# Attention scores and the product with the values on four 64 by 64 tiles, and the output's product behind the fourth transposes

**Profiler page.** One profiled execution on the slowest core, in us unless ns is written; L12 is line 12 of the kernel. 1 busy time (PEld: TensorE's weight loads), 2 busy tenths in 40 slices (PEclk: granted clock), 3 DMA queues, 4 the chain that ended last, 5 costly groups with the idle time before them and its releaser, 6 DMA issues. The chain is left out here.

```text
span 2574.2 us, 65045 instructions
## 1 busy us (share of the span) xinstructions
PE 2488.4 (97%) x17808; PEld 1997.2 (78%) x17808; DVE 1698.3 (66%) x6293; ACT 1655.0 (64%) x4561; POOL 1468.7 (57%) x1446
## 2 busy tenths in 40 slices
PE   8979999999999999999999999999999999994998
PEld 6767777777877777778777777777878777773997
DVE  3336667676676766766666676677766767664775
ACT  3337666676666666666666666666666666663664
POOL 1225666666666666666666666666666666662122
PEclk9989999999999999999999999999999999997999
DMA  8624111111111111111111111111111111111342
GB/s 264 227 93 131 49 50 51 43 42 39 49 49 46 44 47 45 48 45 42 47 44 45 44 45 41 44 44 40 41 32 43 45 42 41 42 57 71 115 172 71
DMA packets 119967, 165.41 MB, mean 64 GB/s; under 512 B 55574, under 2 KB 69910, under 8 KB 117742
## 3 DMA queue, kind: packets, MB, share of 16 engines
q1 hardware_dynamic: 106350, 142.77, 18.6%
q0 software_dynamic: 6656, 11.93, 1.3%
q10 hardware_dynamic: 6912, 10.10, 1.1%
HBM read 115.83 MB, written 58.03 MB: 68 GB/s over the span
## 5 line engine op out<-in xcount | busy, mean ns | idle before, releaser
L1346 POOL TENSOR_SCALAR prob<-prob,inv_total 128x333 f32<-128x333 f32 x512 | 598.2, 1176 | 615.5 <-DVE inv_total L1086 615.5
L1080 DVE CUSTOM_DVE_ANT_0 masked<-score,mask_add 128x333 f32<-128x333 f32 x1024 | 476.1, 503 | 521.4 <-PE score L779 507.2
L964 ACT ACTIVATE prob<-masked,low 128x333 f32<-128x333 f32 x1024 | 576.4, 564 | 251.7 <-DVE low L1080 251.7
L971 ACT ACTIVATE prob_t<-prt 128x384 f32<-128x384 f32 x1024 | 474.3, 492 | 92.5 <-PE prt L803 89.9
L803 PE MATMUL prt<-consts,prob 128*128 128x128 f32 x3072 | 466.0, 274 | 6.5 <-POOL prob L1346 5.5
L817 PE MATMUL proj<-prob_t,v_s 128*64 128x256 f32 (+1 forms) x3072 | 388.6, 388 | 0.6 <-ACT prob_t L971 0.6
L803 PEld LDWEIGHTS prt<-consts,prob 128*128 128x128 f32 x3072 | 355.9, 141 | 27.6 <-issue 8.2
L779 PE MATMUL score<-k_s,q_s 64*128 64x333 f32 x2048 | 364.4, 468 | 0.0
L817 PEld LDWEIGHTS proj<-prob_t,v_s 128*64 128x64 f32 (+1 forms) x3072 | 198.0, 136 | 191.9 <-issue 117.2
L1320 POOL TENSOR_SCALAR mask_add<-mask_in 128x1024 bf16<-128x1024 uint8 x256 | 274.0, 1070 | 21.6
L1091 DVE TENSOR_SCALAR prob<-prob,inv_total 128x333 f32<-128x333 f32 x512 | 271.4, 530 | 18.2
(11 more groups left out here) (215 smaller groups left out, 5707.8 us busy)
## 6 DMA issues: line engine op xcount, KB each, us to landing
mask_in<-in_mask SPq DMA_DIRECT2D x128, 256.0 KB, 2.7
v_s<-gv_dram SPq DMA_DIRECT2D x64, 154.0 KB
k_s<-gk_dram SPq DMA_DIRECT2D x256, 38.5 KB, 1.8
gk_dram<-wi_first ACTq DMA_DIRECT2D x40, 231.0 KB, 4.1
slots_dram<-row SPq DMA_DIRECT2D x16, 514.0 KB, 6.7
slots_in<-slots_dram SPq DMA_DIRECT2D x8, 1028.0 KB, 5.6
gv_dram<-wo_first SPq DMA_DIRECT2D x16, 512.0 KB
x_t_in<-in_x_t SPq DMA_DIRECT2D x32, 256.0 KB, 2.6
```

Source lines behind the costliest of these rows:

```text
L964: act.activation(prob[:, m, 0:NK], masked[:, m, :], ACT.Exp, bias=low[:, c:c + 1], scale=-1.0, accum_out=total[:, c:c + 1]).then_inc(prob_ ...
L971: act.activation(prob_t[:, i, :, t * P:t * P + P], prt[m % 2][:, 0:PW].rearrange("p (k q) -> p k q", k=3), ACT.Copy).then_inc(prob_t_ready, 1)
L1080: dve.tensor_tensor_reduce(masked[:, m, :], score[m][:, 0:NK], mask_add[:, c % (4 * RING), :], -SCALE, 3e38, ALU.add, ALU.min, low[:, c:c ...
L1346: pool.tensor_scalar(prob[:, m, 0:NK], prob[:, m, 0:NK], inv_total[:, c:c + 1], None, ALU.mult).then_inc(pool_weighted, 1)
```

**Starting point.**

| | before |
|---|---|
| time, median of 3 runs | 2576.64 us (2576.52 to 2577.27) |
| profiled execution: its time, its span | 2576.09 us, 2574.2 us |
| TensorE matmul, weight load busy | 2488.4 us (97%), 1997.2 us (78%) |
| VectorE, ScalarE, GpSimd busy | 1698.3 us (66%), 1655.0 us (64%), 1468.7 us (57%) |
| granted TensorE clock, mean | 0.988 of full speed |
| scores, product with the values: matmul busy | 364.4 us, 388.6 us |

**Reference program.**

```python
def _L0_xattn_ref(queries, keys, values, attention_mask, key_grid, value_grid, Wq, bq, Wk, bk, ...):
    ...
    k = keys @ Wk.T + bk
    gk = key_grid @ Wgk.T + bgk
    k_new = jnp.concatenate([k, gk], axis=1)            # 333 keys
    k_new = k_new.reshape(b_s, -1, H, D_K).transpose(0, 2, 3, 1)
    ...
    att = jnp.einsum('bhqd,bhdk->bhqk', q, k_new) * scale
    att_k = jnp.where(attention_mask, -jnp.inf, att[..., :nk])
    att = jnp.concatenate([att_k, att[..., nk:]], axis=-1)
    att = jax.nn.softmax(att, axis=-1)
    out = jnp.einsum('bhqk,bhkd->bhqd', att, v_new)
    out = out.transpose(0, 2, 1, 3).reshape(b_s, nq, H * D_V)
    return out @ Wo.T + bo
```

**Patch.** Each score matmul (64 rows, 128 columns) becomes two of 64 by 64, so that four tiles are in use; `stand` issues an increment of a semaphore on TensorE. The product with the values has its rows halved as well: the upper 64 rows of each key tile are summed into `proj`, the lower 64 into `prt[1]`, and the third key tile is taken with all 128 rows, the rest of `v_s` being set to zero once. ScalarE copies the second part to `o_part`, VectorE adds the two into `o_sum`, and the rounded half and the rest of the output are taken from `o_sum`. The queries' product waits for `o_summed` in place of `o_ready`, and the second transposes wait for `o_copied`. The output's product moves from behind the third transposes to behind the fourth; ScalarE's and VectorE's instructions for it move accordingly.

```diff
@@ -496,6 +496,8 @@
         total = sb("total", [P, STEPS])
         inv_total = sb("inv_total", [P, STEPS])
         prob_t = sb("prob_t", [P, 2, 3, S])
+        o_part = sb("o_part", [P, S])
+        o_sum = sb("o_sum", [P, S])
         o_t = split("o_t", [P, S])
 
         z2 = z
@@ -559,7 +561,8 @@
         prob_ready, inv_ready = sem("prob_ready"), sem("inv_ready")
         dve_weighted, pool_weighted = sem("dve_weighted"), sem("pool_weighted")
         prt_full, prob_t_ready = sem("prt_full"), sem("prob_t_ready")
-        out_full, o_rounded, o_ready = sem("out_full"), sem("o_rounded"), sem("o_ready")
+        out_full, o_copied, o_summed = sem("out_full"), sem("o_copied"), sem("o_summed")
+        o_rounded, o_ready = sem("o_rounded"), sem("o_ready")
         o_proj_full, o_proj_free = sem("o_proj_full"), sem("o_proj_free")
 
         var_ready, rstd_ready, x2_ready = sem("var_ready"), sem("rstd_ready"), sem("x2_ready")
@@ -572,6 +575,7 @@
         scatter_ready, token_ready = sem("scatter_ready"), sem("token_ready")
         dve_chain, dve_router_chain = sem("dve_chain"), sem("dve_router_chain")
         dve_stood, pool_stood, sp_stood = sem("dve_stood"), sem("pool_stood"), sem("sp_stood")
+        pe_stood = sem("pe_stood")
 
         block = ctx.enter_context(nc.Block())
 
@@ -622,8 +626,6 @@
 
             def zero_slots(n):
 
-                if n == 0:
-                    sp.wait_ge(pool_zeros, 1)
                 slot_rows = slots_dram.rearrange("(n p t) c -> n p (t c)", p=P, t=TT)
                 for i in range(n * ZEROED // 4, (n + 1) * ZEROED // 4):
                     sp.dma_start(slot_rows[i], flat(row)).then_inc(slots_zeroed, 16)
@@ -697,6 +699,7 @@
                 sp.wait_ge(weights.gk_stored[i], 16 * len(range(i, n_gk, OUTS)))
             for i in range(VOUTS):
                 sp.wait_ge(weights.gv_stored[i], 16 * len(range(i, n_gv, VOUTS)))
+            sp.wait_ge(pool_zeros, 1)
             periods(sp, period)
 
         @block.tensor
@@ -776,11 +779,17 @@
                                 clear(p - 1, PAIRS - 1, m)
                             else:
                                 clear(p, j - 1, m)
-                        pe.matmul(score[m][:, 0:NK], q_s[half(i), j % RING, t * P:t * P + P],
-                                  k_s[half(i), j % RING, :], start=True, stop=True).then_inc(score_full, 1)
+                    stand(pe, pe_stood)
+                    for c in range(2):
+                        for i in range(2):
+                            mm = pe.matmul(score[2 * t + i][half(c), 0:NK],
+                                           q_s[half(i), j % RING, t * P + c * DK:t * P + c * DK + DK],
+                                           k_s[half(i), j % RING, :], start=True, stop=True)
+                            if c == 1:
+                                mm.then_inc(score_full, 1)
 
             def queries(b, j):
-                wait(pe, o_ready, PAIRS * b + j - 1)
+                wait(pe, o_summed, PAIRS * b + j - 1)
                 pe.wait_ge(k_ready, PAIRS * b + j + 1)
                 multiply(proj[:, 0:S], part(wq, slice(j * P, j * P + P)), x1_t, KC).then_inc(q_full, 1)
 
@@ -798,6 +807,8 @@
             def transposes(p, j, m):
                 s = STEPS * p + 4 * j + m
                 wait(pe, prob_t_ready, s - 1)
+                if m == 1:
+                    wait(pe, o_copied, PAIRS * p + j)
                 pe.wait_ge(dve_weighted if m % 2 else pool_weighted, STEPS // 2 * p + 2 * j + m // 2 + 1)
                 for k in range(3):
                     mm = pe.transpose(prt[m % 2][:, k * P:k * P + P], prob[:, m, k * P:k * P + P], ident)
@@ -810,12 +821,13 @@
                     pe.wait_ge(gv_loaded[1 if j else 0], 16 * b + 16)
                 pe.wait_ge(prob_t_ready, STEPS * b + 4 * j + 4)
                 pe.wait_ge(k_ready, min(PAIRS * b + j + 3, PAIRS * B) if isinstance(b, int) else PAIRS * b + j + 3)
+                stand(pe, pe_stood)
                 for k in range(3):
-                    rows = KT_TILES[k]
                     for i in range(2):
                         h = 2 * j + i
-                        mm = pe.matmul(proj[half(i), S:2 * S], v_s[0:rows, k, h * DK:h * DK + DK],
-                                       prob_t[0:rows, i, k, :], start=(k == 0), stop=(k == 2))
+                        for r, ps in enumerate((proj[:, S:2 * S], prt[1][:, 0:S])):
+                            mm = pe.matmul(ps[half(i), :], v_s[half(r), k, h * DK:h * DK + DK],
+                                           prob_t[half(r), i, k, :], start=(k == 0), stop=(k == 2))
                 mm.then_inc(out_full, 1)
 
             def output(b, j):
@@ -922,16 +934,16 @@
                         queries(p + 1, 0)
                     if attend:
                         transposes(p, j, 2)
-                    if j == 0 and route:
-                        output(p - 1, PAIRS - 1)
-                    if j > 0 and attend:
-                        output(p, j - 1)
                     if j < PAIRS - 2 and attend:
                         keys(p, j + 2)
                     if j >= PAIRS - 2 and front:
                         keys(p + 1, j - PAIRS + 2)
                     if attend:
                         transposes(p, j, 3)
+                    if j == 0 and route:
+                        output(p - 1, PAIRS - 1)
+                    if j > 0 and attend:
+                        output(p, j - 1)
 
             pe.wait_ge(pool_zeros, 2)
             pe.wait_ge(dve_zeros, 1)
@@ -972,9 +984,14 @@
                                prt[m % 2][:, 0:PW].rearrange("p (k q) -> p k q", k=3), ACT.Copy
                                ).then_inc(prob_t_ready, 1)
 
+            def copy_output(b, j):
+                act.wait_ge(out_full, PAIRS * b + j + 1)
+                wait(act, o_summed, PAIRS * b + j)
+                act.activation(o_part[:, :], prt[1][:, 0:S], ACT.Copy).then_inc(o_copied, 1)
+
             def round_output(b, j):
-                act.wait_ge(out_full, PAIRS * b + j + 1)
-                act.activation(o_t[0][:, :], proj[:, S:2 * S], ACT.Copy).then_inc(o_rounded, 1)
+                act.wait_ge(o_summed, PAIRS * b + j + 1)
+                act.activation(o_t[0][:, :], o_sum[:, :], ACT.Copy).then_inc(o_rounded, 1)
 
             def round_x1(n):
                 act.wait_ge(x1_t_full, n + 1)
@@ -1021,11 +1038,15 @@
                         exponential(p, j, 1)
                         exponential(p, j, 2)
                     if j == 0 and route:
+                        copy_output(p - 1, PAIRS - 1)
+                    if j > 0 and attend:
+                        copy_output(p, j - 1)
+                    if attend:
+                        exponential(p, j, 3)
+                    if j == 0 and route:
                         round_output(p - 1, PAIRS - 1)
                     if j > 0 and attend:
                         round_output(p, j - 1)
-                    if attend:
-                        exponential(p, j, 3)
                     others(p, j)
                     if attend:
                         copy_transposed(p, j, 0)
@@ -1091,9 +1112,15 @@
                 dve.tensor_scalar(prob[:, m, 0:NK], prob[:, m, 0:NK], inv_total[:, c:c + 1], None,
                                   ALU.mult).then_inc(dve_weighted, 1)
 
+            def output_sum(b, j):
+
+                dve.wait_ge(o_copied, PAIRS * b + j + 1)
+                wait(dve, o_ready, PAIRS * b + j)
+                dve.tensor_tensor(o_sum[:, :], proj[:, S:2 * S], o_part[:, :], ALU.add).then_inc(o_summed, 1)
+
             def output_rest(b, j):
                 dve.wait_ge(o_rounded, PAIRS * b + j + 1)
-                dve.tensor_tensor(o_t[1][:, :], proj[:, S:2 * S], plain(o_t[0][:, :]), ALU.subtract
+                dve.tensor_tensor(o_t[1][:, :], o_sum[:, :], plain(o_t[0][:, :]), ALU.subtract
                                   ).then_inc(o_ready, 1)
 
             def feature(n, i, ps, dst, link):
@@ -1239,9 +1266,9 @@
                         weigh(p, j, 1)
                         invert(p, j, 2)
                     if j == 0 and route:
-                        output_rest(p - 1, PAIRS - 1)
+                        output_sum(p - 1, PAIRS - 1)
                     if j > 0 and attend:
-                        output_rest(p, j - 1)
+                        output_sum(p, j - 1)
                     if route:
                         if j == 1:
                             residual(p - 1, rlink)
@@ -1256,6 +1283,10 @@
                     if attend:
                         invert(p, j, 3)
                         weigh(p, j, 3)
+                    if j == 0 and route:
+                        output_rest(p - 1, PAIRS - 1)
+                    if j > 0 and attend:
+                        output_rest(p, j - 1)
                     if front:
                         if j == 1:
                             key_features(p + 1, link)
@@ -1413,6 +1444,7 @@
                         scatter(p - 1)
 
```

(1 more changed line is left out.)

**Effect.** Change in run time: +5.8%.

| | after | before |
|---|---|---|
| time, median of 4 runs | 2726.09 us (2722.56 to 2727.46) | 2576.58 us (2575.47 to 2577.27) |
| ratio to before, 95% interval | 1.0579 (1.056 to 1.0597) | |
| span of the profiled execution | 2725.7 us | 2574.2 us |
| granted TensorE clock, mean | 0.987 | 0.988 |

A forecast was written before the change was run, and what follows sets the result against it. TensorE, with matmuls busy 97% of the span, was taken to set the time; 0.45 + 0.05 - 0.2 = 0.30 us per interval, times 256 = 77 us, on 2576.6 gave about 2653 us, range 2590 to 2710.

The forecast's parts named there:

- The keys' wait: Between third transposes and keys on TensorE: keys wait for ScalarE's queries copy, 0.45 us lost per interval, 0.05 at output's new place.
- The four tiles: Scores and values products on TensorE: streams keep their length, the tile shape switch goes, 0.2 us saved per interval.
- The way to a faster kernel: Stream on four tiles runs shorter than on two, 0.6 us per interval instead of 0.2, giving 2551 us; faster 0.13.
- ScalarE's copy and VectorE's sum lie in their idle time: Added copy on ScalarE and sum on VectorE: claimed to fall in idle time, with no term in the sum.
- one interval of eight without gain: Interval with the shortest other work: TensorE comes earlier to the transposes' existing wait for GpSimd, 5.5 us in all; no gain.

**Why the prediction was right in its direction and too low in its amount.**

The forecast was slower by 77 us, 2653 us with a range up to 2710; the kernel took 2726.09 us. The main cause of the loss is that the output's product, moved behind the fourth transposes, no longer stands in front of the keys: with nothing else changed, this move alone took the kernel from 2575.24 to 2694.16 us, 119 us. Two causes that the forecast didn't have take it beyond the range: VectorE's code, loaded again at each turn of the loop since the loop has grown, 34 us, and VectorE and ScalarE, which are late in some intervals with the added work, 1.16 us in a period, about 37 us in 32 periods. (An interval is one pair of heads; the eight of a period, one turn of the loop, are counted from 0 here.)

**The keys' wait: right.** The forecast was that the output's product had covered the time in which ScalarE reads the queries out of the bank that the keys are to go to, and that its removal costs 0.45 us, and 0.05 more at its new place. In interval 5, from which the forecast was read, the keys now start 0.73 us behind the third transposes, where the next product came after 0.25, and 0.06 us behind the end of ScalarE's copy. The move alone costs 0.41 to 0.52 us in every interval, 3.75 in a period of eight, 0.47 on average.

**The four tiles: right in size.** The forecast was that the streams keep their length, that the switch of tile shape between scores and product is saved, and that this gives 0.2 us; interval 5 shows 0.15 behind the scores and 0.04 behind the product. The changed kernel is 0.19 us shorter in that interval than the kernel before with the move alone (8.96 against 9.15), and the whole sum of the forecast, 0.30 us, is what this interval loses (8.96 against 8.66). The Trainium skill's page "TensorEngine Tiling (Array Packing)", section Key Properties, says that a change of the tiling mode, and not of the tile alone, drains the engine; the 0.15 us fit that, but no run changed the tiles alone. The way to a faster kernel, a shorter stream on four tiles, didn't come.

**"ScalarE's copy and VectorE's sum lie in their idle time": wrong.** This is the step that failed: it put the added work at nothing. It took idle time over the whole span for idle time where the instructions were put. Against the kernel before with the move alone, the changed kernel should be 0.19 us shorter in every interval; it is so in intervals 1, 2 and 5 only (0.20, 0.20, 0.19). In intervals 3, 4 and 6 it is 0.20, 0.15 and 0.24 us longer, 1.16 us of a period lost that the forecast had set at nought. In interval 7 it is 0.02 us shorter, 0.17 lost.

Interval 6 shows how. There VectorE has a layer norm to do ahead of the sum, ScalarE waits for the sum, and its copy of the first transposes comes late for the third; timelines of ScalarE, then of TensorE, in the changed kernel:

```profile
1393.01 0.42 ACT L994 ACTIVATE o_t_hi<-o_sum 128x256 fp32r<-128x256 f32 x1 [0.70 <-DVE o_sum L1119]
...
1393.92 0.86 ACT L983 ACTIVATE prob_t<-prt 128x384 f32<-128x384 f32 x2
```

```profile
1394.53 0.54 PE L814 MATMUL prt<-consts,prob 128*128 128x128 f32 x3 [0.30 <-ACT prob_t L983]
```

From the queries' first matmul to these transposes it is 1.25 us on average in interval 6, before 0.79.

In intervals 3 and 4 VectorE is late with the linear attention, whose bank the scores need. The output's rest, the subtraction on VectorE, takes 678 ns on average in place of 422, and 0.99 us at the end of interval 3; so the division of the linear attention behind it ends 0.75 us behind the start of the next scores, with the move alone 0.05. At the start of interval 3 it is another step of the linear attention, 0.76 in place of 0.26. VectorE, then TensorE at the start of interval 4:

```profile
1512.93 0.99 DVE L1123 TENSOR_TENSOR o_t_lo<-o_sum,o_t_hi 128x256 fp32r<-128x256 f32 x1
...
1515.22 0.49 DVE L1153 TENSOR_TENSOR z<-score,lin_den 128x128 f32<-128x128 f32 x2
```

```profile
1514.96 1.68 PE L785 MATMUL score<-k_s,q_s 64*64 64x333 f32 x16
1516.44 0.38 PE L829 MATMUL proj<-prob_t,v_s 64*64 64x256 f32 x1
```

From the scores to the product with the values it is 1.44 and 1.48 us in intervals 3 and 4, elsewhere 1.17. With two additions of 1e-6 of the linear attention left out and VectorE's loop shortened, that division ends at 0.43 us, interval 4 shows 1.17 again and is 0.26 us shorter, interval 3 by 0.09. No run took the sum or the copy away, so for intervals 3 and 6 the late engine is read from the traces only.

In interval 7 no added work is to blame. TensorE waits there for VectorE's masking, 0.42 us each time (13.1 us in 31 waits) where it waited 0.25 (7.6 us in 31), and the waiting product starts 3.07 us behind the scores, before 3.08: what the tiles save is waited away. The forecast had one interval of eight without gain, for another reason, the transposes' wait for GpSimd of 5.5 us; that wait lies in the first and the last period alone, so it was right there by luck.

**VectorE's instructions cost more than their time: not foreseen.** Sum and wait add 16 instructions to VectorE's loop, 306 to 322 as built. From then on the trace shows about 5 packets of instructions for each turn, VectorE stands still for 3.65 us at the turn in place of 2.23, and interval 0 grows. 16 increments of a semaphore in the kernel before, with no work, gave the same: 164 packets in place of 24, 1.21 us in interval 0 alone, 34.1 us. The changed kernel with its loop cut to 306 instructions went back to 25 packets and 8.18 us in interval 0, with 0.22 to 0.27 us from VectorE's branch to its next instruction as in the kernel before, where the changed kernel has 2.7 to 3.5; it took 2678.74 us. So this part is shown from both sides.

**The sum.** In a period: the move 3.75 us, the code 1.17, what intervals 3, 4, 6 and 7 lose 1.33, less eight times 0.19 for the tiles, 4.73 us; measured are 4.76 (72.48 less 67.72), times 32 periods 152 us against 149.5 of the medians. The 1.33 us are themselves a difference to another kernel's intervals, so that the sum comes out does not prove them.

**Was the move a mistake?** Not by itself. With the output's product put back in front of the keys and the rest of the change kept, the kernel took 2768.76 us, 43 us more than with the move: the output now goes through a copy, a sum and a rounding, and TensorE waited 130.2 us for its rest on VectorE. So the parts of the change don't simply add up: the move costs 119 us in the kernel before and saves 43 in the changed one, and the sum above holds for the order in which it takes them. With the longer way of the output, both places that were tried leave TensorE a wait; others were not tried.

**What to carry to other kernels.**

An instruction that stands between two steps of a chain may be what hides a wait: before it is moved, read when the next instruction's inputs are ready, here 0.73 us behind the transposes against the 0.25 that they last. Idle time of an engine is to be read interval by interval, at the place where the new instruction is put, and not from its share of the span; and an instruction whose inputs move to another memory is to be priced anew, here 678 ns in place of 422. A looped kernel has a price for the count of instructions on an engine as well: look at the instruction queue's packets and at the engine's first instruction behind the turn of the loop.

**What the runs showed of the hardware that I had not expected.**

VectorE's loop of 306 instructions ran with 24 or 25 instruction packets in the whole execution, the one of 322 with 164 to 166, and about 1.2 us at each turn reached the end; 120 instructions more ahead of the loop changed nothing. The Trainium skill's page "Runtime: NRT & Kernel Launch", section Instruction fetch mechanics, says that a taken branch to a place outside the code that the engine holds has to wait for a DMA; the packets agree, and so do the 2.7 to 3.5 us from the branch to the next instruction. The same section of the Trainium skill's page says that most engines hold 512 instructions, refilled in blocks of 256. As an estimate from that, a loop of 322 fails to fit only where it touches three blocks, and it can't do so both at its place and 120 instructions later; the 166 packets at both places don't agree with the estimate. The limit between 306 and 322 is what was measured here; what sets it stays open.

The subtraction for the output's rest took 0.42 us as long as one input came from PSUM (0.403 to 0.427 in all intervals of before). With both inputs in SBUF it takes as long where GpSimd is idle or near its end, and up to 1.30 us where GpSimd has just started; the timelines of VectorE and GpSimd in intervals 5 and 6 of the changed kernel:

```profile
1383.89 0.42 DVE L1123 TENSOR_TENSOR o_t_lo<-o_sum,o_t_hi 128x256 fp32r<-128x256 f32 x1
...
1394.29 1.25 DVE L1123 TENSOR_TENSOR o_t_lo<-o_sum,o_t_hi 128x256 fp32r<-128x256 f32 x1
```

```profile
1394.07 1.22 POOL L1351 TENSOR_SCALAR mask_add<-mask_in 128x1024 bf16<-128x1024 uint8 x1
```

It ends at 1395.54, 0.25 us behind GpSimd's instruction (1395.29). The Trainium skill's page "SBUF — State Buffer", section Who interferes with whom, says that a VectorE instruction with two inputs in SBUF contends with a GpSimd instruction that reads SBUF, and that the port pair that they share is an exclusive lock. The trace agrees. With one input in PSUM no such delay shows: GpSimd was at work at the start of 225 of the 256 subtractions of before, and of 223 of the 256 sums of the changed kernel, which have the same shape, and none of these 448 took more than 0.43 us.
